# Expert down products with the weights stationary, and the output transposed back

## What was changed

The down products keep 128 x 128 blocks of the down weights stationary and move all 312 hidden tokens, as the up products do; the result is the output transposed (features on partitions) in four PSUM banks, psY. The bias, transposed once at the start, is added by ScalarE (two chunks) and VectorE (two chunks) while they copy psY to SBUF (`lift`). TensorE transposes the result back into psT, which the token transposes use too, in two portions inside the next expert's up products: parts 0 and 1 behind its second group, part 2 behind its fourth. VectorE multiplies each part with its gate straight from PSUM. The up accumulators go from three banks to two, and the bias is no longer loaded for each expert.

```diff
-    U = 3
+    U = 2
+    HALF = C // 2
...
-        psO = ph.ps("psO", [P, Q, 512])
+        psY = ph.ps("psY", [P, C, 512])
...
+                at_least(pe, out_step, e, 2, Q)
                 for c in range(C):
                     mm = pe.transpose(psT[:, (j * Q + q) % 2, c * S:(c + 1) * S],
...
                     mm.then_inc(upped, 1)
+                    if m in (1, 3) and (not isinstance(e, int) or e >= 1):
+                        turn_back(e - 1, range(0, 2) if m == 1 else range(2, Q))
+
+            def turn_back(e, qs):
+
+                if qs.start == 0:
+                    pe.wait_ge(lifted_act, (e + 1) * HALF)
+                    pe.wait_ge(lifted_dve, (e + 1) * (C - HALF))
+                for q in qs:
+                    if q >= 2:
+                        pe.wait_ge(out_step, e * Q + q - 1)
+                    for c in range(C):
+                        mm = pe.transpose(psT[0:S, q % 2, c * P:(c + 1) * P], yT[:, c, q * S:(q + 1) * S], g.ident[:, :])
+                    mm.then_inc(out_turned, 1)
...
-                at_least(pe, out_step, e, 1, 2 * Q)
+                at_least(pe, lifted_act, e, 1, HALF)
+                at_least(pe, lifted_dve, e, 1, C - HALF)
...
-                        for q in range(Q):
-                            s = slice(q * S, (q + 1) * S)
-                            pe.matmul(psO[0:S, q, :], hid_hi[0:w, m, s], dn_hi[0:w, m, :], start=(m == 0), stop=False)
-                            pe.matmul(psO[0:S, q, :], hid_hi[0:w, m, s], dn_lo[0:w, m, :], start=False, stop=False)
-                            mm = pe.matmul(psO[0:S, q, :], hid_lo[0:w, m, s], dn_hi[0:w, m, :],
-                                           start=False, stop=(m == M - 1))
+                        for c in range(C):
+                            acc, cols = psY[:, c, 0:K], slice(c * P, (c + 1) * P)
+                            pe.matmul(acc, dn_hi[0:w, m, cols], hid_hi[0:w, m, :], start=(m == 0), stop=False)
+                            pe.matmul(acc, dn_hi[0:w, m, cols], hid_lo[0:w, m, :], start=False, stop=False)
+                            mm = pe.matmul(acc, dn_lo[0:w, m, cols], hid_hi[0:w, m, :], start=False, stop=(m == M - 1))
                         mm.then_inc(downed, 1)
...
             tiles(pe, X, [(1, up), (1, down)], R)
+            turn_back(X - 1, range(Q))
...
+            def lift(e, j):
+
+                at_least(act, downed, e, 0, M)
+                at_least(act, out_turned, e, 1, Q)
...
+                for c in range(HALF):
+                    act.activation(yT[:, c, :], psY[:, c, 0:K], ACT.Identity, bias=bdnT[:, c, bass.ds(e, 1)])\
+                        .then_inc(lifted_act, 1)
...
-            tiles(act, X, [(0, prepare), (0, raise_parts), (0, activate)], R)
+            tiles(act, X, [(0, prepare), (0, raise_parts), (1, lift), (0, activate)], R)
...
+            def lift(e, j):
+
+                at_least(v, downed, e, 0, M)
+                at_least(v, out_turned, e, 1, Q)
+                for c in range(HALF, C):
+                    v.tensor_scalar(yT[:, c, :], psY[:, c, 0:K], bdnT[:, c, bass.ds(e, 1)], None, ALU.add)\
+                        .then_inc(lifted_dve, 1)
+
             def weigh(e, j):
...
-                at_least(v, downed, e, 0, M)
                 for q in range(Q):
-                    outs(v.tensor_tensor(y[0:S, k, q, :], psO[0:S, q, :], bdn[0:S, k, :], ALU.add))
-                    outs(v.tensor_scalar(y[0:S, k, q, :], y[0:S, k, q, :], gate[0:S, j, q:q + 1], None, ALU.mult))
+                    v.wait_ge(out_turned, e * Q + q + 1)
+                    v.sem_inc(waited, 1)
+                    outs.go(v.tensor_scalar(y[0:S, k, q, :], psT[0:S, q % 2, :], gate[0:S, j, q:q + 1], None, ALU.mult))
...
-            tiles(v, X, [(0, stage), (2, prepare), (2, lower_parts), (1, locate), (3, weigh), (2, split)], R)
+            tiles(v, X, [(0, stage), (2, prepare), (2, lower_parts), (3, lift), (1, locate), (3, weigh), (2, split)], R)
```

More of the change, by code:

```diff
@@ L1218, in experts @@
         bup = ph.sb("bup", [P, X // GR, M])
-        bdn = ph.sb("bdn", [P, 2, D])
+        bdn = ph.sb("bdn", [X, D])
+        bdnT = ph.sb("bdnT", [P, C, X])
+        yT = ph.sb("yT", [P, C, K])
         y = ph.sb("y", [P, 2, Q, D])
@@ L1233, in experts @@
         psU = ph.ps("psU", [P, U, 512])
-        psO = ph.ps("psO", [P, Q, 512])
+        psY = ph.ps("psY", [P, C, 512])
         gm, gx, scattered = ph.sems("gm", 2), ph.sems("gx", 2), ph.sems("scattered", 2)
-        up_loaded, dn_loaded, bias_loaded, biases = ph.sems("up_loaded", C), ph.sems("dn_loaded", 2), \
-            ph.sems("bias_loaded", 2), ph.sem("biases")
+        up_loaded, dn_loaded, biases = ph.sems("up_loaded", C), ph.sems("dn_loaded", 2), ph.sem("biases")
+        down_bias, bias_turned, bias_ready, lifted_act, lifted_dve, out_turned = (
+            ph.sem(n) for n in ("down_bias", "bias_turned", "bias_ready", "lifted_act", "lifted_dve", "out_turned"))
         staged, located, turned, x_high, x_low, up_high, up_low, dn_high, dn_low, upped, activated = (
@@ L1245, in _ @@
         def _(sp):
+            sp.dma_start(bdn[:, :], b_down).then_inc(down_bias, 16)
             for m in range(M):
@@ L1271, in load @@
                                      down_rows[bass.ds(e * F + FULL * P, F - FULL * P), :]).then_inc(dn_loaded[k % 2], 16)
[L1272 to L1275, removed]
             tiles(sp, X, [(0, load)], R)
@@ L1300, in scatter @@
             def scatter(e, j):
-                at_least(pool, out_step, e, 0, 2 * Q)
+                at_least(pool, out_step, e, 0, Q)
                 pair_landed(pool, scattered, e, j, Q, 1)
@@ L1356, in down @@
                         turn(e + 1, (j + 1) % R, k)
+            pe.wait_ge(down_bias, 16)
+            for c in range(C):
+                mm = pe.transpose(psY[:, 0, c * X:(c + 1) * X], bdn[:, c * P:(c + 1) * P], g.ident[0:X, 0:X])
+            mm.then_inc(bias_turned, 1)
             for q in range(Q):
                 turn(0, 0, q)
+            pe.wait_ge(bias_ready, 1)
             tiles(pe, X, [(1, up), (1, down)], R)
+            turn_back(X - 1, range(Q))
         @block.scalar
@@ L1385, in raise_parts @@
                         .then_inc(dn_high, 1)
+            def lift(e, j):
+                at_least(act, downed, e, 0, M)
+                at_least(act, out_turned, e, 1, Q)
+                if isinstance(e, int) and e == 0:
+                    act.wait_ge(bias_ready, 1)
+                for c in range(HALF):
+                    act.activation(yT[:, c, :], psY[:, c, 0:K], ACT.Identity, bias=bdnT[:, c, bass.ds(e, 1)])\
+                        .then_inc(lifted_act, 1)
             def activate(e, j):
@@ L1404, in _ @@
             chain = Chain(v, located, L)
-            outs = Chain(v, out_step, 2 * Q)
+            outs = Chain(v, out_step, Q)
             def stage(e, j):
@@ L1422, in locate @@
                 pair_landed(v, scattered, e, j, Q, 4)
-                at_least(v, out_step, e, R, 2 * Q)
+                at_least(v, out_step, e, R, Q)
                 for q in range(Q):
@@ L1437, in weigh @@
                 outs.at(e)
-                pair_landed(v, bias_loaded, e, j, 1)
                 pair_landed(v, scattered, e, j, Q, 2)
-                at_least(v, downed, e, 0, M)
                 for q in range(Q):
-                    outs(v.tensor_tensor(y[0:S, k, q, :], psO[0:S, q, :], bdn[0:S, k, :], ALU.add))
-                    outs(v.tensor_scalar(y[0:S, k, q, :], y[0:S, k, q, :], gate[0:S, j, q:q + 1], None, ALU.mult))
+                    v.wait_ge(out_turned, e * Q + q + 1)
+                    v.sem_inc(waited, 1)
+                    outs.go(v.tensor_scalar(y[0:S, k, q, :], psT[0:S, q % 2, :], gate[0:S, j, q:q + 1], None, ALU.mult))
                 outs.end()
@@ L1465, in split @@
                         .then_inc(hid_low, 1)
-            tiles(v, X, [(0, stage), (2, prepare), (2, lower_parts), (1, locate), (3, weigh), (2, split)], R)
+            v.wait_ge(bias_turned, 1)
+            v.tensor_copy(bdnT[:, :, :].rearrange("p c e -> p (c e)"), psY[:, 0, 0:C * X]).then_inc(bias_ready, 1)
+            v.wait_ge(bias_ready, 1)
+            tiles(v, X, [(0, stage), (2, prepare), (2, lower_parts), (3, lift), (1, locate), (3, weigh), (2, split)], R)
 def attention_scores(nc, g, H, Wqkv, bqkv, score, value):
```

## What the kernel has to compute

```python
G_ek, idx_ek = jax.lax.top_k(Sm.T, k)              # k = 312 tokens for each of 32 experts
tokens = xf[idx_ek]
up = jnp.einsum('gjkh,ghf->gjkf', tok_g, W_up) + b_up[:, None, None, :]
act = jax.nn.silu(up).reshape(E, k, D_FF)
Eout = jnp.einsum('ekf,efh->ekh', act, W_down) + b_down[:, None, :]
weighted = G_ek[..., None] * Eout
y = jnp.zeros((bs, H), dtype=x.dtype).at[idx_ek.reshape(-1)].add(weighted.reshape(-1, H))
```

## Where the time went without the edit

| | |
|---|---|
| time, median of 3 | 4209.92 us |
| profiled execution | 4210.74 us, span 4209.0 us |
| TensorE matmul busy | 3413.8 us (81% of the span), 16811 matmuls |
| VectorE / ScalarE / GpSimd busy | 2659.6 / 1239.1 / 1414.7 us |
| 1900 to 2300 us (experts): TensorE busy, clock | 396.96 of 400 us, granted 1.00 |
| same stretch: VectorE / ScalarE busy | 188.65 / 164.66 us |
| up matmuls, 3 lines x 1408 | 436.8 + 436.6 + 435.9 us, 310 ns of one |
| down matmuls, 3 lines x 1056 | 421.5 + 415.4 + 415.4 us, 393 to 399 ns of one |

### Its profile

How to read it: one execution, slowest core, us unless ns; L and a number is a source line. 1 busy time by engine, 2 the same in 40 slices (tenths; PEclk the granted TensorE clock), 3 DMA queues, 4 the chain that set the end, 5 groups by cost and what they waited for, 6 DMA issues and landing times. The chain is left out here.

```text
span 4209.0 us, 60863 instructions
## 1 busy us (share of the span) xinstructions
PE 3413.8 (81%) x16811; PEld 2667.0 (63%) x16812; DVE 2659.6 (63%) x6025; ACT 1239.1 (29%) x2287; POOL 1414.7 (34%) x1753
## 2 busy tenths in 40 slices
PE   4876377888877410899999999999949996688999
PEld 3610255666677410788888888888838884575766
DVE  7765797894367677454544545445428887776776
ACT  0122144452211100443443434344311111113443
POOL 0176387783255201132222222223113330006552
PEclk9999699999955555899999999999979998798999
DMA  1043222333399401454544534445322210126664
GB/s 51 0 126 80 63 93 83 110 97 120 118 310 310 150 0 36 131 143 102 144 124 113 134 102 137 128 107 142 95 71 60 58 55 17 74 94 147 160 156 107
DMA packets 254792, 457.41 MB, mean 109 GB/s; under 512 B 66065, under 2 KB 71482, under 8 KB 254064
## 3 DMA queue, kind: packets, MB, share of 16 engines
q1 hardware_dynamic: 180899, 288.95, 20.9%
q0 software_dynamic: 62368, 145.38, 15.8%
q10 hardware_dynamic: 11318, 20.54, 1.3%
HBM read 327.73 MB, written 126.85 MB: 108 GB/s over the span
## 5 line engine op out<-in xcount | busy, mean ns | idle before, releaser
L1336 PE MATMUL experts_psU<-experts_x_hi,experts_up_hi 128*128 128x312 f32 (+1 forms) x1408 | 436.8, 310 | 15.4 <-issue 11.8
L1337 PE MATMUL experts_psU<-experts_x_lo,experts_up_hi 128*128 128x312 f32 (+1 forms) x1408 | 436.6, 310 | 0.0
L1338 PE MATMUL experts_psU<-experts_x_hi,experts_up_lo 128*128 128x312 f32 (+1 forms) x1408 | 435.9, 310 | 0.0
L1350 PE MATMUL experts_psO<-experts_dn_hi,experts_hid_hi 128*104 128x512 f32 (+1 forms) x1056 | 421.5, 399 | 0.0
L1351 PE MATMUL experts_psO<-experts_dn_lo,experts_hid_hi 128*104 128x512 f32 (+1 forms) x1056 | 415.4, 393 | 0.0
L1352 PE MATMUL experts_psO<-experts_dn_hi,experts_hid_lo 128*104 128x512 f32 (+1 forms) x1056 | 415.4, 393 | 0.0
L1296 POOL DMA_INDIRECT experts_xg<-xn,experts_token_i x96 | 100.6, 1048 | 768.6 <-DVE experts_token_i L1432 749.1
L1464 DVE TENSOR_TENSOR experts_hid_lo<-experts_hid,experts_hid_hi 128x312 fp32r<-128x312 f32 (+1 forms) x352 | 161.6, 482 | 231.5 <-ACT experts_hid L1398 228.2
L1456 DVE TENSOR_TENSOR experts_dn_lo<-experts_dn_raw,experts_dn_hi 128x1536 fp32r<-128x1536 f32 (+1 forms) x128 | 207.9, 1624 | 122.5 <-ACT experts_dn_hi L1384 122.5
L1336 PEld LDWEIGHTS experts_psU<-experts_x_hi,experts_up_hi 128*128 128x128 f32 (+1 forms) x1408 | 265.4, 188 | 19.3 <-issue 17.3
L1396 ACT ACTIVATE experts_hid_hi<-experts_psU,experts_bup 128x312 fp32r<-128x312 f32 (+1 forms) x352 | 183.7, 522 | 296.7 <-PE experts_psU L1338 260.3
(11 more groups left out here) (391 smaller groups left out, 8506.9 us busy)
## 6 DMA issues: line engine op xcount, KB each, us to landing
experts_dn_raw<-in_L_ffn_W_down SPq DMA_DIRECT2D x96, 768.0 KB, 4.6
experts_up_raw<-in_L_ffn_W_up SPq DMA_DIRECT2D x32, 682.5 KB, 10.0
conv<-gcn_diff SPq DMA_DIRECT2D x80, 256.0 KB, 2.0
stats_xt<-in_x SPq DMA_DIRECT2D x78, 256.0 KB, 2.7
route_xt<-in_x SPq DMA_DIRECT2D x78, 256.0 KB, 4.8
x<-route_xt SPq DMA_DIRECT2D x78, 256.0 KB, 4.3
xn<-route_xn ACTq DMA_DIRECT2D x78, 256.0 KB, 4.8
two_xt<-x SPq DMA_DIRECT2D x78, 256.0 KB, 2.8
```

The lines of the kernel that those rows point to most:

```text
L1336: pe.matmul(acc, up_hi[:, c, cols], x_hi[:, c, :], start=(c == 0), stop=False)
L1337: pe.matmul(acc, up_hi[:, c, cols], x_lo[:, c, :], start=False, stop=False)
L1338: mm = pe.matmul(acc, up_lo[:, c, cols], x_hi[:, c, :], start=False, stop=(c == C - 1))
L1350: pe.matmul(psO[0:S, q, :], hid_hi[0:w, m, s], dn_hi[0:w, m, :], start=(m == 0), stop=False)
```

## Forecast, written ahead of the run

TensorE was taken to set the pace, priced by the distance between matmul starts. From 4210 us, less 126 for the down matmuls, plus 37 for transposes and 6 for waits, came 4127 us, range 4105 to 4160.

## Measured

Faster: a run takes 1.5% less time than it did.

The changed kernel took 4147.34 us (median of 3, 4138.01 to 4149.52) against 4209.92 us: ratio 0.9846, 95% interval 0.9833 to 0.986. It is faster by 62.6 us. The profiled execution's span is 4147.5 us; before it was 4209.0 us.

A forecast was written before the change was run, and what follows sets the result against it.

The forecast's parts named there:

- The main term: Down matmuls per expert: 99 at 0.231 us become 132 at 0.143 us, saving 4.0 us, 126 us over 32 experts.
- The rival: Down matmuls: 128-column weight loads stop hiding, 25.1 us an expert instead of 22.9; with transposes 4317 us; chance of slower 0.03.
- Transposing the output back: Inside the next expert's up products: twelve transposes cost about 1.15 us an expert, 37 us in all; first-portion wait 0.1 to 0.3 us.
- The order inside the up products: VectorE during up products: lifts, slot finding, three 0.5 us scalings, hidden split about 9 us on; fifth activation not held up.
- Two up accumulators sufficed: Up products: two accumulators suffice because both activations of a group take about 1 us of a 1.7 us group.
- The step that was off: Experts' stage: per-expert amounts taken over all 32 experts, 126 us saved, 37 us for transposes, 3 to 10 us of waits.

## Looking back

### Why the prediction was right, and where 20 us went

The forecast was 4127 us (4105 to 4160), faster; measured were 4147.34 us, against 4209.92 us before. The main cause is the down products: with the down weights stationary and the hidden tokens moved, an expert's down part fell from 23.99 to 20.11 us. TensorE runs most of the 32 experts as a loop of four experts a round; an expert is called regular when no return of that loop stands beside it.

- **The main term was right.** Giving the down products the up matmuls' shape replaced 99 matmuls, 0.231 us apart, by 132, 0.144 us apart: the down part of a regular expert fell by 3.88 us against 4.0 predicted. Fewer columns are moved (132 x 312 instead of 99 x 512, 19% less), since the stationary block is 128 wide instead of 104. This is what made the kernel faster.
- **The rival fell.** It had weight loads of 128 columns, listed at 0.19 us, no longer hide behind the matmuls, and 4317 us. They stayed hidden: the new matmuls kept the 0.144 us pitch, and there was no idle time before them.
- **Transposing the output back was a little under-priced.** Predicted were 1.15 us for twelve transposes and 0.1 to 0.3 us of wait for the lift, the copy of the result to SBUF that they read; the up part, in which they stand, grew by 1.51 us (18.97 to 20.48 us). With every transpose done twice it grew by another 1.31 us, 0.109 us each.
- **The order inside the up products was read rightly, with one reason missing.** VectorE's split of the hidden tokens into high and low parts was forecast about 9 us after the first up matmul and began at 9.4 us, since the three scalings ahead of it took 0.7 to 0.75 us each instead of 0.5. With both portions of the transposes an up group earlier the kernel took 46.8 us more, waiting 1.7 us an expert for the lift; with both a group later 20.7 us more, waiting 0.7 us for an activation. Two up accumulators sufficed, as forecast. The kernel before with two instead of three was 19.8 us slower: its seventh up group is due 10.4 us after the first up matmul, and the activation that frees its accumulator ends at 11.1 us. After the change that activation ends no earlier (11.4 us), but the transposes let the seventh group come only at 11.9 us. The forecast did not name this as its reason.
- **The step that was off** is the multiplication of one regular expert by 32. The sum came to 83 us of gain; the spans of the two traces differ by 61.5. A regular expert gained 2.38 us (predicted about 2.6), 76 us in all, 7 us less than forecast. The four returns of TensorE's loop cost 29.1 us instead of 21.8, the first expert gained nothing (2.3 us missing: with two accumulators TensorE waited 3.5 us for its first activations), and the stage's start and end took 0.9 us more. That leaves 65.7 us, which is what the experts' stage lost in the traces (1443.8 to 1378.1 us). The last 4.2 us are no part of the change: this execution entered the stage that much later, in code that the change leaves alone; runs of the kernel before alone lie between 4200 and 4216 us.

The returns are shown, not argued: with TensorE's loop written out the changed kernel took 4117.22 us and the kernel before 4189.65 us, a distance of 72.4 us instead of 62.6. Why a return stops TensorE for longer after the change (4.2 to 4.8 us instead of 3.2 to 3.6) stays open.

### What to carry to other kernels

Price a stream of matmuls by the distance of their starts, and choose as stationary the operand that fills all 128 columns; a transposed result costs twelve short transposes here, less than half of what it saves. A regular iteration times their number is not the stage: look for the iterations that are not regular, above all where a loop returns. Moving the returns by two experts, away from the bursts of bulk loads, was worth 23 us here, and writing the loop out on the engine that sets the pace 30 us.

### What was not expected of the hardware

- A return of TensorE's loop stopped it for 4.2 to 4.8 us where 405 to 412 GB/s of weights were on the DMA engines, and for 1.6 to 1.8 us where nothing was. In the kernel before, the same returns took 3.2 to 3.6 us at 399 to 416 GB/s. The same weights did not slow TensorE when it ran on without a branch.
- Behind a 4.3 us stop the granted clock was 0.50 (1.2 GHz of 2.4): it had been 1.00 before, fell within the stop, and the next up matmuls started 0.26 us apart instead of 0.143. Behind stops of 1.75 us it stayed at 1.00. With the output's transposes one up group earlier TensorE stood for 2.0 us in every regular expert, and the clock stayed at 1.00 too: the up part grew by 1.72 us, no more than the wait itself.
- At clock 0.50 the pitch of 0.26 us is 312 columns at one for each cycle of 1.2 GHz; at 1.00 (2.4 GHz) those columns would take 0.130 us by the same reckoning, and 0.143 us were measured, with 128-wide and with 85-wide weight blocks alike. What the remaining 0.013 us are was not tried.
